# Gates, first norm, attention maxima and step order in an AdaLN block of gated delta net, attention and experts

**Profiler page.** One profiled execution on the slowest core, in us unless ns is written; L12 is line 12 of the kernel. 1 busy time (PEld: TensorE's weight loads), 2 busy tenths in 40 slices (PEclk: granted clock), 3 DMA queues, 4 the chain that ended last, 5 costly groups with the idle time before them and its releaser, 6 DMA issues. The chain is left out here.

```text
span 3005.2 us, 72788 instructions
## 1 busy us (share of the span) xinstructions
PE 2353.8 (78%) x30475; PEld 1507.8 (50%) x30475; DVE 1837.0 (61%) x3856; ACT 1470.9 (49%) x2543; POOL 990.3 (33%) x1349
## 2 busy tenths in 40 slices
PE   3787886879678888587957888758895787975888
PEld 1455665326446566523634656642463465664245
DVE  3666655756457665585555767458465566645945
ACT  3556542752455564285245556437324554544832
POOL 1455553100244544400024554440003445543000
PEclk9789898889779888899978898889897889897979
DMA  2000000010000000001000000000100000000010
GB/s 59 2 2 2 3 3 1 1 55 1 9 2 2 2 2 3 1 1 55 1 9 2 2 2 3 3 1 1 55 1 9 2 2 2 3 2 1 1 55 8
DMA packets 35712, 27.63 MB, mean 9 GB/s; under 512 B 5022, under 2 KB 34726, under 8 KB 35366
## 3 DMA queue, kind: packets, MB, share of 16 engines
q1 hardware_dynamic: 35366, 22.75, 2.8%
HBM read 20.65 MB, written 2.10 MB: 8 GB/s over the span
## 5 line engine op out<-in xcount | busy, mean ns | idle before, releaser
L1055 DVE SCALAR_TENSOR_TENSOR conv_acc<-conv_ps,taps,conv_acc 128x506 f32<-128x506 f32 (+2 forms) x576 | 427.6, 744 | 143.7 <-ACT conv_acc L836 132.1
L1616 DVE TENSOR_REDUCE row_max<-max_ps 128x2 f32<-128x1024 f32 x256 | 303.7, 1221 | 45.3 <-PE max_ps L1473 43.5
L1600 ACT ACTIVATE probs<-sT_ps 128x512 f32<-128x512 f32 x512 | 268.5, 612 | 64.5 <-PE sT_ps L1497 64.4
L561 PE MATMUL conv_ps<-hT,w_kqv 128*128 128x512 f32 x384 | 247.3, 730 | 16.2 <-DVE conv_acc L1055 15.5
L1855 ACT ACTIVATE gate_silu<-gate_ps 128x512 f32<-128x512 f32 x144 | 85.7, 598 | 265.6 <-PE up_ps L1794 265.5
L1497 PE MATMUL sT_ps<-q_T,k_T 64*128 64x512 bf16 x512 | 164.4, 416 | 40.3 <-ACT probs L1600 27.9
L1330 POOL TENSOR_TENSOR o_sq<-o_tile 128x768 f32<-128x768 f32 x64 | 93.9, 1467 | 282.1 <-ACT o_tile L979 276.9
L577 PE MATMUL work_ps<-ident,conv_out 128*128 128x128 f32 x768 | 139.6, 313 | 55.7 <-ACT conv_out L853 36.7
L1265 POOL TENSOR_TENSOR seg_rhs<-g,tri 128x512 f32<-128x512 f32 x48 | 50.4, 1049 | 397.2 <-DVE g L1026 241.3
L1282 POOL TENSOR_TENSOR kq_ss<-kq_ss,minus_half 128x16 f32<-128x16 f32 x48 | 139.3, 2902 | 123.4 <-DVE kq_ss L1080 122.6
L836 ACT ACTIVATE conv_acc<-conv_ps,taps 128x512 f32<-128x512 f32 x192 | 132.1, 688 | 92.2 <-PE conv_ps L561 91.2
(11 more groups left out here) (346 smaller groups left out, 5414.4 us busy)
## 6 DMA issues: line engine op xcount, KB each, us to landing
gate_up_w<-in_L_ffn_e_gate SPq DMA_DIRECT2D x4, 1024.0 KB, 5.6
gate_up_w<-in_L_ffn_e_up SPq DMA_DIRECT2D x4, 1024.0 KB, 7.9
down_w<-in_L_ffn_e_down SPq DMA_DIRECT2D x8, 512.0 KB, 8.7
x<-in_L_attn_hidden_states SPq DMA_DIRECT2D x10, 256.0 KB, 4.1
out<-h_ffn SPq DMA_DIRECT2D x16, 128.0 KB, 2.5
w_kqv<-in_L_attn_Wv SPq DMA_DIRECT2D x1, 768.0 KB
wg<-in_L_attn_Wg SPq DMA_DIRECT2D x1, 768.0 KB
wo<-in_L_attn_Wo SPq DMA_DIRECT2D x1, 768.0 KB
```

The costliest lines, as they stand in the source:

```text
L561: pe.matmul(conv(b), t.w[:, w * 128:(w + 1) * 128], t.hT[:, :, PAD + start:PAD + start + N], start=True, stop=True).then_inc(conv_ps, 1)
L1055: ve.scalar_tensor_tensor(out=ac[:, b % 2, :, d:N], in0=conv(b)[:, :, 0:N - d], scalar=t.taps[:, w, j:j + 1], in1=ac[:, b % 2, :, d:N], op ...
L1600: a.activation(pt[:, M % PR, e, :], score_bank("score", n)[:, :], ACT.Exp).then_inc(exp_ok, 1)
L1616: v.tensor_reduce(mx[:, s, q, h:h + 2], mb[u % 2][:, :, :], AX, ALU.max).then_inc(max_ok, 1)
```

**Timings so far.**

- Time, median of 3 runs: 3018.16 us (3014.08 to 3018.7)
- The profiled execution's own time: 3006.78 us
- Its span in the trace: 3005.2 us
- TensorE (PE) busy: 2353.8 us, 78%
- VectorE (DVE) busy: 1837.0 us, 61%
- ScalarE (ACT) busy: 1470.9 us, 49%
- GpSimd (POOL) busy: 990.3 us, 33%
- Mean granted clock of TensorE: 0.877 of full speed

**Reference program.**

```python
mod = silu(c) @ wmod                      # six rows of 128 for each of the 8 sequences
h = layernorm(x) * (1 + ca) + sa          # x: 8 sequences x 512 tokens x 128
# gated delta net, 12 heads, keys of 64, values of 128
q, k, v = (silu(causal_conv(h @ W, taps)) for W, taps in ...)
gk   = -exp(A_log) * softplus(h @ Wgk + dt_bias)      # the gates of the diff
beta = sigmoid(h @ Wb + b_b)
S = S * exp(gk); S = S + k (v - k S) * beta; o = q S  # token after token
x = x + ga * ((rmsnorm(o) * g_norm_weight * silu(h @ Wg)) @ Wo)
h = layernorm(x) * (1 + cb) + sb
# attention of 16 heads of 8, then 8 experts, top 2, and a shared one
X = h + softmax(q2 @ k2.T * scale) @ v2 @ wo
h2 = rmsnorm(X)
moe = shared(h2) + sum(combine[e] * (silu(h2 @ gate[e]) * (h2 @ up[e])) @ down[e])
out = x + gb * (X + moe)
```

**Change tried.**

- The gates of a pair leave the delta net. `gate_products`, `gate_scalars` and the rest now run in the experts' jobs 11 to 15 of the pair before; for the first pair they run in the new phase `load_and_start`.
- `load_weights` and `start_pair` are one phase. x and the modulation are loaded first, and several semaphores stand in place of one for all loads.
- The maxima of attention are put into the queries in four DVE operations for six: the negation is gone (the keys hold -1 in place of 1), and the last remainder is written to its slot at once. The last part of queries and keys is written at once too. The first turned blocks have a new order, and the products for the maxima are spread anew between those of the scores by `SPREAD`.
- Attention's output divides two tiles at a time.
- All marks of `M` are new, so that the order of the delta net's steps is another on every engine.
- In the experts, the next pair's norm starts in jobs 1 and 2 for 3 and 5.

```diff
--- before.py
+++ after.py
...
-def load_weights(nc, t, src):
+class GateTiles:
...
+def gate_products(pe, t, G, z):
+    for c in range(TILES):
+        m = pe.matmul(z[:, c * 2 * NH:(c + 1) * 2 * NH], t.hS[:, c, :], t.wgb[:, :], start=True, stop=True)
+    m.then_inc(G.z_ps, 1)
+
+
+def gate_sums(pe, t, G, stat):
+    pe.wait_ge(G.g_ok, 3)
+    gf = t.g[:, :, :].rearrange("p c h -> p (c h)")
+    pe.matmul(stat[0], t.upto[:, :], gf, start=True, stop=True)
+    pe.matmul(stat[1], t.later[:, :], gf, start=True, stop=True)
+    pe.matmul(stat[2], t.ones[:, :], t.gmask[:, :, :, :].rearrange("p c s h -> p (c s h)"),
+              start=True, stop=True).then_inc(G.stat_ps, 1)
+
+
+def gate_scalars(a, t, G):
+    a.wait_ge(G.z_ok, 1)
+    a.activation(t.beta[:, :, :], G.zb[:, :, :], ACT.Sigmoid).then_inc(G.beta_ok, 1)
+    a.wait_ge(G.z_ok, 2)
+    a.activation(G.ze[:, :, :], G.za[:, :, :], ACT.Exp, scale=-1.0).then_inc(G.e_ok, 1)
+
+
+def gate_logs(a, t, G):
+    a.wait_ge(G.l_in, 1)
+    a.activation(G.ze[:, :, :], G.ze[:, :, :], ACT.Ln).then_inc(G.l_ok, 1)
+
+
+def gate_decays(a, t, G, stat):
+    rows2 = [slice(0, 64), slice(64, 128)]
+    a.wait_ge(G.stat_ps, 1)
+    a.activation(t.nGam[:, :, :].rearrange("p c h -> p (c h)"), stat[0], ACT.Exp).then_inc(G.stat_ok, 1)
+    a.activation(t.kdec[:, :, :].rearrange("p c h -> p (c h)"), stat[1], ACT.Exp).then_inc(G.stat_ok, 1)
+    gv = stat[2].rearrange("p (c s h r) -> p r (c s) h", c=TILES, s=2, r=2)
+    for r in range(2):
+        a.activation(t.gam_all[rows2[r], :, :, :].rearrange("p c s h -> p (c s) h"),
+                     gv[rows2[r], r, :, :], ACT.Exp).then_inc(G.stat_ok, 1)
+
+
+def gate_inputs(v, t, G, zin, link):
+    hs = [128, TILES, NH]
+    v.wait_ge(G.z_ps, 1)
+    z = zin.rearrange("p (c z) -> p c z", c=TILES)
+    link(v.tensor_tensor(G.zg[:, :, :], z[:, :, 0:NH], bc(t.hrow[:, 0:NH].unsqueeze(1), *hs), ALU.add))
+    v.tensor_tensor(G.zb[:, :, :], z[:, :, NH:2 * NH], bc(t.hrow[:, NH:2 * NH].unsqueeze(1), *hs), ALU.add).then_inc(G.z_ok, 1)
+    link(v.tensor_scalar(G.za[:, :, :], G.zg[:, :, :], -1.0, None, ALU.mult))
+    v.tensor_tensor(G.za[:, :, :], G.zg[:, :, :], G.za[:, :, :], ALU.max).then_inc(G.z_ok, 1)
+
+
+def gate_sums_in(v, t, G, link):
+    v.wait_ge(G.e_ok, 1)
+    v.tensor_scalar(G.ze[:, :, :], G.ze[:, :, :], 1.0, None, ALU.add).then_inc(G.l_in, 1)
+    link(v.tensor_scalar(G.zg[:, :, :], G.zg[:, :, :], 0.0, None, ALU.max))
+
+
+def gate_rates(v, t, G, link):
+    hs = [128, TILES, NH]
+    v.wait_ge(G.l_ok, 1)
+    link(v.tensor_tensor(G.zg[:, :, :], G.zg[:, :, :], G.ze[:, :, :], ALU.add))
+    v.tensor_tensor(t.g[:, :, :], G.zg[:, :, :], bc(t.nA[:, :].unsqueeze(1), *hs), ALU.mult).then_inc(G.g_ok, 1)
+    v.wait_ge(G.g_ok, 1)
+    v.tensor_copy(t.gmask[0:CK, :, 0, :], t.g[0:CK, :, :]).then_inc(G.g_ok, 1)
+    v.tensor_copy(t.gmask[CK:128, :, 1, :], t.g[CK:128, :, :]).then_inc(G.g_ok, 1)
+
+
+def gate_ends(v, t, G, link):
+    v.wait_ge(G.stat_ok, 4)
+    v.wait_ge(G.beta_ok, 1)
+    link(v.tensor_tensor(t.kdec[:, :, :], t.kdec[:, :, :], t.beta[:, :, :], ALU.mult))
+    link(v.tensor_scalar(t.nGam[:, :, :], t.nGam[:, :, :], -1.0, None, ALU.mult))
+
+
+def load_and_start(nc, t, src):
 
     p = Phase(nc)
     row = p.sb("head_row", [1, 3 * NH])
...
         def _(sp):
+            sp.dma_start(crow[:, :], src["L0_c"]).then_inc(mod_in, 16)
+            sp.dma_start(wmod[:, :], src["L0_wmod"]).then_inc(mod_in, 16)
+            for s in range(2):
+                sp.dma_start(t.x[s * CK:(s + 1) * CK, :, :],
+                             src["L0_attn_hidden_states"][s:s + 1, :, :].rearrange("a (c t) d -> t (a c) d", t=CK)).then_inc(x_in, 16)
+            for name, at in (("L0_attn_dt_bias", 0), ("L0_attn_b_b", NH), ("L0_attn_A_log", 2 * NH)):
+                sp.dma_start(row[:, at:at + NH], src[name].rearrange("(a c) -> a c", a=1)).then_inc(rows_in, 16)
+            sp.dma_start(t.wgb[:, 0:NH], src["L0_attn_Wgk"]).then_inc(loaded, 16)
+            sp.dma_start(t.wgb[:, NH:2 * NH], src["L0_attn_Wb"]).then_inc(loaded, 16)
+            sp.dma_start(gnw[:, :], src["L0_attn_g_norm_weight"].rearrange("(p a) -> p a", a=1)).then_inc(scale_in, 16)
+            sp.dma_start(t.wo[:, :, :], src["L0_attn_Wo"].rearrange("(h p) d -> p h d", p=DV)).then_inc(scale_in, 16)
             for name, at, w in (("L0_attn_Wk", 0, KD), ("L0_attn_Wq", KD, KD), ("L0_attn_Wv", 2 * KD, VD)):
                 sp.dma_start(t.w[:, at:at + w], src[name]).then_inc(loaded, 16)
             for name, at, w in (("L0_attn_conv_k", 0, KD), ("L0_attn_conv_q", KD, KD), ("L0_attn_conv_v", 2 * KD, VD)):
                 sp.dma_start(t.taps[:, at // 128:(at + w) // 128, :],
                              src[name].rearrange("(b p) k -> p b k", p=128)).then_inc(loaded, 16)
...
             sp.dma_start(t.n2w[:, :], src["L0_ffn_norm2_w"].rearrange("(p a) -> p a", a=1)).then_inc(loaded, 16)
-        NLOAD = 16 * 23
+            sp.wait_ge(loaded, 16 * 16)
 
         @block.gpsimd
         def _(g):
...
             pe.wait_ge(c_silu, 1)
             pe.transpose(misc_ps[:, 1, 0:B], csil[:, :], t.ident[0:B, 0:B]).then_inc(cT_ps, 1)
             pe.wait_ge(cT_sb, 1)
             for c in range(2):
                 m = pe.matmul(misc_ps[0:B, 2 + c, 0:384], cT[:, :], wmod[:, c * 384:(c + 1) * 384], start=True, stop=True)
             m.then_inc(mod_ps, 1)
+            pe.wait_ge(rows_in, 48)
+            pe.matmul(misc_ps[:, 0, 0:3 * NH], t.ones[0:1, :], row[:, :], start=True, stop=True).then_inc(row_done, 1)
+            pe.wait_ge(sel_ok, 1)
+            pe.wait_ge(mod_rows, 1)
+            pe.matmul(ps[:, 0, :], sel[:, :], t.mod[:, 0:512], start=True, stop=True)
+            pe.matmul(ps[:, 1, 0:256], sel[:, :], t.mod[:, 512:768], start=True, stop=True).then_inc(mod_ok, 1)
+            for c in range(TILES):
...
+            pe.wait_ge(hS_ok, 2)
+            pe.wait_ge(loaded, 16 * 16)
+            gate_products(pe, t, G, z_in)
+            gate_sums(pe, t, G, stat)
 
         @block.vector
         def _(v):
             link = linker(v, vchain)
-            v.wait_ge(loaded, NLOAD)
+            nlink = linker(v, vch)
+
+            def centred(b):
+                cs = half(b)
+                x, h, z, mean, var = t.x[:, cs, :], cen[:, cs, :], sq[:, cs, :], st[:, 0, cs], st[:, 1, cs]
+                v.wait_ge(x_in, 32)
+                nlink(v.tensor_reduce(mean, x, AX, ALU.add))
+                nlink(v.tensor_scalar(mean, mean, 1.0 / HID, None, ALU.mult))
+                nlink(v.tensor_tensor(h, x, bc(mean.unsqueeze(2), *sh), ALU.subtract))
+                nlink(v.tensor_tensor(z, h, h, ALU.mult))
+                nlink(v.tensor_reduce(var, z, AX, ALU.add))
...
-            v.wait_ge(nA_done, 1)
-            link(v.tensor_scalar(t.nA[:, :], t.nA[:, :], -1.0, None, ALU.mult))
-            link(v.tensor_scalar(t.wo[:, :, :].rearrange("p h d -> p (h d)"), t.wo[:, :, :].rearrange("p h d -> p (h d)"),
-                                 gnw[:, 0:1], None, ALU.mult))
...
-    hS_ok = p.sem("hS_ok")
-    with nc.Block() as block:
-        @block.sync
-        def _(sp):
-            for s in range(2):
-                sp.dma_start(t.x[s * CK:(s + 1) * CK, :, :],
-                             src["L0_attn_hidden_states"][bass.ds(2 * i + s, 1), :, :]
-                             .rearrange("a (c t) d -> t (a c) d", t=CK)).then_inc(x_in, 16)
...
-
...
-                a.activation(t.hS[:, 4 * b:4 * b + 4, :].rearrange("p c t -> p (c t)"), ps[:, 2 + b, :],
-                             ACT.Copy).then_inc(hS_ok, 1)
-
...
-            for c in range(TILES):
-                pe.wait_ge(h_ok, c // HALF + 1)
-                m = pe.transpose(ps[:, 2 + c // 4, (c % 4) * 128:(c % 4 + 1) * 128], cen[:, c, :], t.ident[:, :])
-                if c % 4 == 3:
-                    m.then_inc(hT_ps, 1)
+                nlink(v.tensor_tensor(h, h, bc(st[:, 1, half(b)].unsqueeze(2), *sh), ALU.mult))
+                nlink(v.tensor_tensor(h, h, row_of(1), ALU.mult))
+                v.tensor_tensor(h, h, row_of(0), ALU.add).then_inc(h_ok, 1)
+            v.wait_ge(nA_done, 1)
+            link(v.tensor_scalar(t.nA[:, :], t.nA[:, :], -1.0, None, ALU.mult))
+            glink = linker(v, G.gch)
+            gate_inputs(v, t, G, z_in, glink)
+            gate_sums_in(v, t, G, glink)
+            gate_rates(v, t, G, glink)
+            gate_ends(v, t, G, glink)
+            v.wait_ge(scale_in, 32)
...
@@ -313,50 +398,47 @@
 P = 12
 LAG = 16
 M = dict(
-    z_mm=(-48.4456, -8.1469, -8.1469, -8.1469), stat_mm=(-0.4096, 0.061, 0.061, 0.061),
-    conv_mm=(0.5735, -0.2643, -0.4065, -0.6632), tok_mm=(2.598, 1.2494, 1.673, 1.5606),
...
-    sec_e=(3.9234, 14.2455, 11.385, 0), sec_mm=(25.3406, -19.435, -4.429, 0),
-    sec_out=(25.7061, 46.3814, -22.7863, 0), y1_mm=(14.7067, 14.0925, 15.2452, 15.481),
-    near_out=(14.54, 13.8824, 13.866, 14.7344), blocks_out=(-30.3706, -56.5921, -79.6686, -38.5858))
```

(197 more changed lines are left out.)

372 lines of the change are left out of this document (146 added, 226 removed).

**After the run.** Run time went down by 5.0%.

| | before | after |
|---|---|---|
| Time, median | 3016.12 us (4 runs, 3009.76 to 3018.7) | 2868.85 us (4 runs, 2848.55 to 2873.49) |
| Ratio | | 0.9502, 95% interval 0.9463 to 0.9541 |
| Span of the profiled execution | 3005.2 us | 2871.9 us |
| Mean granted clock of TensorE | 0.877 | 0.890 |

The page of the kernel after, its first part: busy time, share of the span, instructions; and two strings of its second part.

The account below looks back on a forecast made before the run. The prediction costed each stage by itself, with no overlap between stages and pairs multiplied by four; TensorE paces the experts' last jobs. Gates, start, attention and order gave 3018 - 30 - 4 - 20 - 6 = 2958 us, range 2915 to 2995.

Parts of the forecast that it names:

- the last term of the sum: Delta net: the new order of its steps, which no row prices, saves 6 us; 1% of the stage is 20 us.
- a risk on one side: Delta net: the new order leaves an engine waiting 16 us or more in each, ending at 3025 us; slower had chance 0.06.
- 30 us net for the gates: Delta nets and experts: moving the gates saves 44 us in all, costs 14 in the experts, net -30.
- 44 saved in the delta nets: Start of each delta net: without the gates some 11 us go from each pair, 44 us in all.
- 14 spent in the experts: Experts' last jobs: the gates' 22 small products and sums add 3 to 4 us in each pair, 14 in all.
- 4 for the start: Loading and first norm: early loads start the modulation sooner, so the first delta net starts some 4 us sooner.
- 1 us was forecast: Start of the delta net: without the gates a convolution product needs about 1 us to reach ScalarE.
- ScalarE's table changes: Experts' last jobs: these have slack beside TensorE, the engine that sets the pace there.
- Forecast were 20 us: Attention and its output: fewer operations per group, denser start and halved division save 20 us net.
- 0.4 us per group: Attention, after the last maximum: two operations less, of 0.2 us each, give 13 us over 32 groups.
- 2 forecast for start and division together: Attention and its output: the denser start and the halved division give perhaps 2 us a pair.

**Why the prediction was wrong.**

**The main cause is the new order of the delta net's steps, which the prediction put at 6 us.** With the gates moved and attention as before, the kernel took 2970.2 us with the old order and 2869.4 us with the new one on the same chip: 100.8 us. In their profiled executions the difference is 99.8 us, and 99 of it lie in the delta net. With the new order alone in the kernel before, the time fell from 3006.8 to 2899.9 us, 107 us, of which 13 are attention with the same steps at a higher clock. With everything changed but the order, the kernel took 0.9783 of the time before, for 0.9502 with the order too: 85 us. The step that failed is the last term of the sum: the prediction found no row that prices the order and took 6 us for it, where the runs show 85 to 107. The time came out 46 us below the lower end of the range of 2915 to 2995 us.

**Rows for an upper bound were there.** In pair 2's delta net of the kernel before TensorE is idle for 109 us of 471 (121.25 + 320.48 + 29.41 less 87.13 + 264.31 + 10.76), and it is granted 0.75, 0.90 and 0.69 of its clock in the three parts. A new order of all queues can move both, and both moved. The order was treated as a risk on one side and as 6 us on the other, though it acts on nearly two thirds of the kernel (471 of 740 us per pair; the prediction read 490).

**Where the order's 100.8 us lie.** In the two profiled executions, 2967.5 and 2867.7 us long, 31.8 us are less idle time of TensorE and 68.0 us are the same 30497 matmuls running in 2282.7 us for 2350.7. In pair 2's scan, the part from the first product with the state to the last one, the granted clock is 0.93 for 0.88. No run holds the clock while the order changes, so how much of the idle time and of the clock would be won without the other stays open. In one place of the run with the old order the clock falls after a stretch in which TensorE waits. Windows of 10 us of the first pair (window, its length, the busy time of TensorE's matmuls and weight loads, VectorE, ScalarE and GpSimd with their instructions, the granted clock, the DMA share and GB/s):

```profile
110.00:120.00 10.00, 4.70 (x71) 2.82 (x72) 8.62 (x17) 7.10 (x12) 5.96 (x17) 1.00 0.00 0
120.00:130.00 10.00, 7.35 (x360) 5.40 (x348) 2.50 (x4) 4.65 (x8) 2.13 (x2) 0.59 0.02 5
130.00:140.00 10.00, 8.00 (x106) 4.29 (x103) 5.33 (x11) 6.14 (x9) 2.89 (x3) 0.50 0.01 2
140.00:150.00 10.00, 8.81 (x108) 4.87 (x107) 0.00 (x0) 4.77 (x8) 4.97 (x17) 0.50 0.01 2
```

TensorE is busy for 4.70 of 10 us at the full 2.4 GHz, with three waits of 1.3 to 1.7 us for ScalarE's and VectorE's steps on the convolutions. From 121.8 us on it is granted half, 1.2 GHz, for 30.7 us. Over the 87 falls of the clock in that trace TensorE was busy for 69% of the 10 us before, in the mean, and for 79% of the whole span; single falls follow far busier stretches, up to 94%. So the link to the waits is seen, but not isolated. The Trainium skill, page "TensorE: Matmul & The Clock Gate", section "What's actually happening", says that a monitor passes half or all of the clock's pulses by how busy TensorE has been of late, and that half is the resting state. The two levels and the fall after the quiet window agree with it.

**The order needs all engines.** It is no better queue of a single engine. With the new order on TensorE and ScalarE alone the kernel took 2932.7 us, with that on VectorE and GpSimd alone 3033.8 us, where the old order on all four took 2942.8 us (that run on another chip, where the kernel before differed by 0.6 us). The first is not clear of the noise, the second is 91 us slower: TensorE then waits for VectorE's new state for 28.0 us in one scan, for 8.1 with the old order everywhere.

**Gates and first norm: right in kind, close in size partly by luck.** Forecast were 30 us net for the gates (44 saved in the delta nets, 14 spent in the experts) and 4 for the start, 34 in all. With the order and attention put back, the kernel took 2970.2 us for 3006.8: 36.6 us. But 13 us of that are attention, whose steps are the same in both (132.6 and 129.3 us per pair, the granted clock 0.89 to 0.93 and 0.93). In the stages that the move touches the two profiled executions show some 23 us. The first convolution's product now reaches ScalarE 2.1 us after the delta net's start for 12.3; 1 us was forecast. Yet from the delta net's first product to attention's first product only 7.6 us per pair are gained, 30 us for the 44 forecast: in pair 2 the scan took 324.9 us for 320.5. The experts, from the router's first product to the last addition of x, took 108.5 us for 106.0, 10 us in all for the 14 forecast. The first delta net starts 2.5 us sooner (46.46 for 48.92 us), for the 4 forecast: the norm ends some 16 us sooner, but the first pair's gates now stand behind it. No run separates the gates from the norms.

In the kernel after, the sixteen products with the gates' weights start between 707.2 and 708.8 us in pair 1, and the sums run from 724.63 to 725.57 us. ScalarE's table changes were hidden, as forecast: from 707.19 to 725.57 us TensorE is busy without a gap. Each table load takes 1.28 us in these traces; the Trainium skill, page "ScalarE: Activation LUTs", section "What ACT_TABLE_LOAD costs", states 1283 ns, which agrees, and a drain of some 1380 ns on top. The relay of the kernel before has no such drain: the load for the exponential starts at 791.90 us, and the exponential follows it at 793.19; here the measurement decides.

**Attention: the mechanism held, the terms did not all.** Forecast were 20 us. With the old order on both sides the new attention took the kernel from 2970.2 to 2942.8 us, 27.4 us; with the new order on both sides, from 0.9544 to 0.9502 of the time before, 13 us with intervals that overlap. In the stages it is 5.1 us per pair (129.3 to 124.2), less 1.5 us that attention's output and the experts lost. The four steps for six were put at 0.4 us per group, and the time from the end of a group's last maximum to its first exponential fell from 3.65 to 3.27 us in the median. The period of a group went from 12.0 to 11.6 us; the prediction had called it 13. What was sized too low is the start: the first exponential comes 32.8 us after the first product of attention before and 28.3 to 29.2 after, so some 4 us per pair against 2 forecast for start and division together. A part of this is lost again in the last group: its sixteen exponentials take 9.7 us where TensorE has its full clock and 13.6 in pairs 2 and 4 of the kernel after, where it falls to half. In attention's output the division by twos was expected to help, and it did not: from the copy of x to the router's first product it is 16.4 us with the old code and 17.5 to 18.4 with the new one in the run with the old order.

**What to carry to other kernels.**

A change of order across all queues needs a price even when no row names it: the idle time of the pacing engine, and its share of time at half clock, give an upper estimate of what it can give. Orders that were made together should be kept together: here one half alone gave nothing clear of the noise, and the other alone cost 91 us. Before moving a relay of small steps out of a stage's start, read how long the first large operation stood behind it, and charge only what the pacing engine of the new place must add. Do not count all of that wait as won: here 7.6 of 10.2 us per pair were. And look for stages that the change does not touch but whose time moved, before a total that fits is called right.

**What the runs showed of the hardware.**

- The same 30497 matmuls took 2282.7 or 2350.7 us, 3% apart, by the order in which the engines are fed; the mean granted clock was 0.907 and 0.872. That was twice the idle time that the new order took away.
- A single mean hides this: attention with unchanged code took 129.1 and 129.3 us per pair in two runs and 132.6 us in the kernel before, with different stretches at half clock.
